# Decoder of two layers: fills as 32-bit words by chunk, first keys fetched on ScalarE's queue, recurrence begun on half a chunk, input products late in their half chunk

**Profile.** How to read it: one execution, slowest core, us unless ns; L and a number is a source line. 1 busy time by engine, 2 the same in 40 slices (tenths; PEclk the granted TensorE clock), 3 DMA queues, 4 the chain that set the end, 5 groups by cost and what they waited for, 6 DMA issues and landing times.

```text
span 1591.9 us, 49074 instructions
## 1 busy us (share of the span) xinstructions
PE 1529.6 (96%) x20210; PEld 1055.7 (66%) x20210; DVE 821.7 (52%) x2568; ACT 595.8 (37%) x2778; POOL 38.1 (2%) x60
## 2 busy tenths in 40 slices
PE   5498799999999999999999999999999999999998
PEld 4365267766777776767777777776766667666555
DVE  6746734387751179665212555753464433633264
ACT  1133151624237732422777555212522235322220
POOL 1100000000000000000000000000000000000000
PEclk9699789999999999999999998999989999999999
DMA  7324100110000020000001131000000010000100
GB/s 215 68 88 85 31 2 1 24 36 3 2 2 3 12 41 9 2 2 2 9 4 30 62 103 30 1 1 2 16 2 2 15 36 2 2 2 19 31 1 14
DMA packets 45472, 40.23 MB, mean 25 GB/s; under 512 B 9723, under 2 KB 44486, under 8 KB 45254
## 3 DMA queue, kind: packets, MB, share of 16 engines
q1 hardware_dynamic: 45254, 37.11, 9.9%
HBM read 25.81 MB, written 10.80 MB: 23 GB/s over the span
## 4 chain that ended last, share of the span: by engine, by line
PE 91%; DVE 6%; DMA 1%; issue 1%; ACT 0%; SPq 0%; DVEq 0%; ACTq 0%
PE b L509 20%; PE b L528 12%; PE b L1583 8%; PE b L1363 7%; PE b L1635 6%; PE b L993 5%; PE b L964 4%; PE b L734 4%; PE b L909 3%; PE b L690 3%; DVE mx L918 3%; PE b L1244 3%; PE b L1219 2%; PE b L451 2%; PE b L645 2%; PE b L493 1%
## 5 line engine op out<-in xcount | busy, mean ns | idle before, releaser
L509 PEld LDWEIGHTS b<-hp,whp 128*128 128x128 f16 x12276 | 481.0, 96 | 251.0 <-ACT hp L554 147.9
L509 PE MATMUL b<-hp,whp 128*128 128x2 f16 x12276 | 534.4, 165 | 2.0 <-DVE hp L560 0.8
L560 DVE TENSOR_TENSOR hp<-hist,hp 128x4 f16<-128x4 f32 x1023 | 165.7, 162 | 494.2 <-ACT hist L555 484.5
L554 ACT ACTIVATE hp<-b 128x4 f16<-128x4 f32 x1024 | 178.8, 175 | 536.6 <-PE b L509 525.0
L528 PE MATMUL b<-whp 128*128 128x512 f16 (+7 forms) x1038 | 256.0, 348 | 0.0
L918 DVE TENSOR_REDUCE mx<-b 128x1 f32<-128x512 f32 (+3 forms) x304 | 188.2, 657 | 5.4 <-PE b L912 4.8
L978 ACT ACTIVATE vp<-b 128x512 f32<-128x512 f32 x288 | 170.6, 603 | 25.0 <-PE b L967 13.3
L555 ACT ACTIVATE hist<-b 128x4 f32<-128x4 f32 x1024 | 178.8, 175 | 0.0
L1583 PE MATMUL b<-vp,heads 128*128 128x512 f16 x576 | 164.4, 379 | 0.0
L1363 PE MATMUL b<-we,xT 128*128 128x256 f32 x512 | 126.6, 391 | 0.0
L909 PE MATMUL b<-heads 128*128 128x512 f16 (+3 forms) x384 | 112.8, 332 | 7.1 <-DVE mx L918 3.7
(11 more groups left out here) (202 smaller groups left out, 1594.6 us busy)
## 6 DMA issues: line engine op xcount, KB each, us to landing
x_qs<-qx_scr SPq DMA_DIRECT2D x48, 128.0 KB
qx_scr<-xq_pair SPq DMA_DIRECT2D x16, 256.0 KB, 2.1
heads<-q_scr SPq DMA_DIRECT2D x24, 128.0 KB, 4.4
heads<-k_scr SPq DMA_DIRECT2D x48, 64.0 KB, 2.5
x<-in_x SPq DMA_DIRECT2D x8, 256.0 KB, 6.1
we<-in_L_ffn_We SPq DMA_DIRECT2D x2, 1024.0 KB
q_scr<-tail SPq DMA_DIRECT2D x8, 256.0 KB, 3.3
k_scr<-tail SPq DMA_DIRECT2D x8, 256.0 KB, 2.2
```

Source lines behind the costliest of these rows:

```text
L509: return pe.matmul(self.z(t)[:, m], self.w.whp[:, a, k, m * P:(m + 1) * P], self.g.hp16[:, (t - 1) % 2, part, k, :], start=False, stop=Tru ...
L554: act.activation(self.g.hp16[:, t % 2, 0], self.z(t), ACT.Tanh, scale=1 / LIFT).then_inc(self.s["hi_ready"], 1)
L560: v.tensor_tensor(self.g.hp16[:, t % 2, 1], self.g.hist[:, :, :, t % (4 * HALF)], self.g.hp16[:, t % 2, 0], ALU.subtract).then_inc(self.s[ ...
```

**Old kernel.**

| what | us |
|---|---|
| median of three runs | 1586.08 (1584.55 to 1588.29) |
| profiled execution's own time | 1593.49 |
| its span | 1591.9 |
| TensorE busy | 1529.6 (96%) |
| TensorE busy from 40 to 60 us | 0.00 |
| granted clock 180 to 200, 200 to 220 us | 0.50, 0.75 |
| filler matmuls (L528) from 300 to 500 us, from 1100 to 1500 us | 44.3, 110.9 |
| steps (L554) up to 400, from 400 to 430 us | 124, 22 |
| steps from 430 to 460, from 1010 to 1050 us | 0, 0 |

**Reference program.**

```python
x = x + self_attention(layernorm(x))        # causal, 16 heads of 16
x = x + cross_attention(layernorm(x), ctx)  # 77 context tokens, masked
x = x + linear_experts(layernorm(x))        # 8 experts of 256x256, top 2
x = x + recurrence(layernorm(x))            # over the 1024 tokens:
...                                         #   h = tanh(x_t @ Wi.T + bi + h @ Wh.T + bh)
x = x + cross_attention(layernorm(x), ctx)  # second weights, with biases
x = x + gated_experts(layernorm(x))         # shared part and 16 experts, top 4
```

**Patch.** The fills of the padded tiles are written as 32-bit words, and those of the keys chunk by chunk; the fill of the values covers only the columns that stay one. The keys of chunk 0 are fetched from ScalarE's queue, ahead of other loads. Chunk 1 to 3 of layer norm and projections get ranks behind the other work of chunk 0. `start` makes the input products of one half chunk and waits for its two tiles; the twelve pieces of each later half chunk come at steps 100 to 123 of the half chunk before, two steps apart, where they came from step 16 on, eight steps apart. The third norm's rank is 45 in place of 60, ahead of the experts' 50.

```diff
-        self.piece_at = {HALF * (h - 1) + 16 + 8 * i + (1 - parity): (h, parity, m, k, i)
-                         for h in range(2, NH) for i, (parity, m, k) in enumerate(self.pieces)}
+        self.piece_at = {HALF * (h - 1) + 100 + 2 * i + (1 - parity): (h, parity, m, k, i)
+                         for h in range(1, NH) for i, (parity, m, k) in enumerate(self.pieces)}
...
-        st.add("pe", "start", self.start, 1, 6.0, lambda i: rank)
+        st.add("pe", "start", self.start, 1, 3.0, lambda i: rank)
...
     def start(self, pe, _):
-        pe.wait_ge(self.norm.s["stored"], 4)
+        pe.wait_ge(self.norm.s["stored"], 2)
...
-        for h in range(2):
-            for parity, m, k in self.pieces:
-                last = self.inject(pe, h, parity, m, k, first=h == 0 and m == 0 and k == 0)
+        for parity, m, k in self.pieces:
+            last = self.inject(pe, 0, parity, m, k, first=m == 0 and k == 0)
         last.then_inc(self.s["started"], 1)
...
-        if h in (3, 4):
+        if h == 3:
             act.wait_ge(self.s["started"], 1)
-        if h >= 5:
-            act.wait_ge(self.s["injected"], h - 4)
+        if h >= 4:
+            act.wait_ge(self.s["injected"], h - 3)
...
-        self.proj = Projection(st, "qk", 2 * KD, xT, [(c, w, ln) for c in range(NK)], block, rank, room.pair)
+        self.proj = Projection(st, "qk", 2 * KD, xT, [(c, w, ln) for c in range(NK)], block, lambda c: AHEAD * c + 10, room.pair)
...
-        st.add("sp", "self_load_k", self.load_k, NK, 7.5, lambda c: rank(c) + 0.21, after=8.0)
+        st.add("act", "self_load_k0", lambda act, _: self.load_k(act, 0), 1, 7.0, lambda _: rank(0) + 0.21, after=6.0)
+        st.add("sp", "self_load_k", lambda sp, i: self.load_k(sp, i + 1), NK - 1, 7.5, lambda i: rank(i + 1) + 0.21,
+               after=8.0, behind=[("self_load_k0", lambda i: 1)])
...
+               behind=[("self_highest", lambda i: i - FIRST_BANKS + 1)])
...
-        sp.wait_ge(self.w.s["ks_ones"], 2 * B)
+        sp.wait_ge(self.w.s["ks_ones"], B * (c + 1))
...
-        v.memset(self.layers[layer].ks.rearrange("p b h t -> p (b h t)"), 0.0).then_inc(self.s["zeroed"], 1)
+        v.memset(self.layers[layer].ks_words, 0.0).then_inc(self.s["zeroed"], 1)
...
-            v.memset(self.qs[:, half * (i - 1):half * i].rearrange("p h n -> p (h n)"), 1.0).then_inc(self.s["oned"], 1)
+            v.memset(self.qs[:, half * (i - 1):half * i].rearrange("p h n -> p (h n)").bitcast(F32), ONES16
+                     ).then_inc(self.s["oned"], 1)
...
-        ln3 = ChunkNorm(st, "n3", lambda i: (experts.s["mixed"], (E0 + 1) * (i + 1)), tile_rank(0, 60),
+        ln3 = ChunkNorm(st, "n3", lambda i: (experts.s["mixed"], (E0 + 1) * (i + 1)), tile_rank(0, 45),
...
-                v.memset(attn.qs[:, H // 2 * i:H // 2 * i + H // 2].rearrange("p h n -> p (h n)"), 0.0
-                         ).then_inc(s["qs_zeros"], 1)
-            elif i < 6:
-                b, half = (i - 2) // 2, (i - 2) % 2
-                v.memset(attn.ks[:, b, H // 4 * half:H // 4 * (half + 1)].rearrange("p h n -> p (h n)"), 1.0
-                         ).then_inc(s["ks_ones"], 1)
...
+                v.memset(heads[:, 8192 + 2048 * (i - 3):8192 + 2048 * (i - 2)], 0.0).then_inc(s["qs_zeros"], 1)
             else:
-                v.memset(wx1.one_row[:], 1.0).then_inc(s["row_in"], 1)
+                c, b = (i - 5) // B, (i - 5) % B
+                v.memset(heads[:, 4096 * b:4096 * (b + 1)].rearrange("p (r t) -> p r t", r=H // 2)[
+                    :, :, P * c:P * (c + 1)], ONES16).then_inc(s["ks_ones"], 1)
...
-            if i < 2:
-                v.memset(attn.va[:, NT // 2 * i:NT // 2 * (i + 1)].rearrange("p t w -> p (t w)"), 1.0
+            if i == 0:
+                v.memset(attn.va[:, :, 0:H * VW].rearrange("p t (h w) -> p t h w", w=VW)[:, :, :, DH], 1.0
                          ).then_inc(s["va_ones"], 1)
+            if i == 1:
+                v.memset(attn.va[:, :, H * VW:VP], 1.0).then_inc(s["va_ones"], 1)
```

More of the change, by code:

```diff
@@ L312 @@
 MASKED = -65504.0
+FIRST_BANKS = 3
+AHEAD = 200
+ONES16 = (1 + 0x3C00 / 2 ** 23) / 2 ** 7
 def tile_of(j):
@@ L470, in __init__ @@
         self.pieces = [(parity, m, k) for parity in range(2) for m in range(KD) for k in range(KD + 1)]
-        self.piece_at = {HALF * (h - 1) + 16 + 8 * i + (1 - parity): (h, parity, m, k, i)
-                         for h in range(2, NH) for i, (parity, m, k) in enumerate(self.pieces)}
-        self.clear_at = {HALF * (h - 1) + 2 + parity: (h, parity) for h in range(2, NH) for parity in range(2)}
+        self.piece_at = {HALF * (h - 1) + 100 + 2 * i + (1 - parity): (h, parity, m, k, i)
+                         for h in range(1, NH) for i, (parity, m, k) in enumerate(self.pieces)}
+        self.clear_at = {HALF * (h - 1) + 2 + parity: (h, parity) for h in range(1, NH) for parity in range(2)}
         st.ops["pe"]["idle"] = self.idle
-        st.add("pe", "start", self.start, 1, 6.0, lambda i: rank)
+        st.add("pe", "start", self.start, 1, 3.0, lambda i: rank)
         st.add("act", "tanh", self.tanh, S, 0.14, lambda i: rank, after=(0.086, 0.135), chain=lambda i: 0.0)
@@ L517, in hi @@
             h, parity = self.clear_at[t - 2]
-            pe.wait_ge(self.s["zeroed"], 2 * (h - 2) + parity + 1)
+            pe.wait_ge(self.s["zeroed"], 2 * (h - 1) + parity + 1)
         pe.wait_ge(self.s["hi_ready"], t)
@@ L817, in __init__ @@
         of_block = lambda n: rank(self.units[self.blocks[n][0]][0])
-        st.add("pe", "self_v", self.make_v, 2 * NH * KD, 0.43, lambda i: chunk_of_tile(i // KD) + 0.095,
+        st.add("pe", "self_v", self.make_v, 2 * NH * KD, 0.43, lambda i: AHEAD * (i // KD // TC) + 10.095,
                opens=lambda i: ("self_v", i // KD) if i % KD == 0 else None)
-        st.add("act", "self_vkeep", self.keep_v, 2 * NH, 0.38, lambda j: chunk_of_tile(j) + 0.12,
+        st.add("act", "self_vkeep", self.keep_v, 2 * NH, 0.38, lambda j: AHEAD * (j // TC) + 10.12,
                closes=lambda j: ("self_v", j))
-        st.add("sp", "self_load_q", self.load_q, NK, 5.0, lambda c: rank(c) + 0.21, after=8.0)
-        st.add("sp", "self_load_k", self.load_k, NK, 7.5, lambda c: rank(c) + 0.21, after=8.0)
+        st.add("sp", "self_load_q", self.load_q, NK, 4.4, lambda c: rank(c) + 0.21, after=8.0)
+        st.add("act", "self_load_k0", lambda act, _: self.load_k(act, 0), 1, 7.0, lambda _: rank(0) + 0.21, after=6.0)
+        st.add("sp", "self_load_k", lambda sp, i: self.load_k(sp, i + 1), NK - 1, 7.5, lambda i: rank(i + 1) + 0.21,
+               after=8.0, behind=[("self_load_k0", lambda i: 1)])
         st.add("pe", "self_first", self.first_pass, len(self.items),
                lambda i: self.items[i][2] * (0.0535 * self.items[i][4] + 0.01) + 0.06 * self.items[i][2] * self.is_diagonal(i),
-               lambda i: chunk_of_tile(self.items[i][0]) + 0.22, opens=lambda i: ("self_first", i))
+               lambda i: chunk_of_tile(self.items[i][0]) + 0.22, opens=lambda i: ("self_first", i),
+               behind=[("self_highest", lambda i: i - FIRST_BANKS + 1)])
         st.add("v", "self_highest", self.highest, len(self.items),
@@ L999, with __init__ @@
 class CrossAttention:
-    def __init__(self, st, name, layers, chunks, xT, scr, rank, room, first):
+    def __init__(self, st, name, layers, chunks, xT, scr, rank, room, first, later):
         self.st, self.g, self.name, self.layers, self.chunks = st, st.g, name, layers, chunks
@@ L1022, in __init__ @@
         early = lambda i: layers[i].early
-        st.add("v", name + "_zero", self.zero, 2, 1.2, early, behind=first)
-        st.add("v", name + "_one", self.one, 4, lambda i: (0.4, 1.0, 1.0, 0.4)[i], lambda i: early(i // 3), behind=first)
+        st.add("v", name + "_zero", self.zero, 2, 1.4, early, behind=first)
+        st.add("v", name + "_one", self.one, 4, lambda i: (0.5, 1.2, 1.2, 0.5)[i], lambda i: early(i // 3), behind=first)
         st.add("pe", name + "_k", self.make_k, 2 * KD, 0.6, lambda i: early(i // KD), opens=lambda m: (name + "k", m))
@@ L1029, in __init__ @@
         st.add("sp", name + "_keep_k", self.keep_k, 2 * KD, 0.7, lambda i: early(i // KD), after=4.0)
-        st.add("sp", name + "_rows_k", self.rows_k, 2, 5.2, early, after=4.0)
-        st.add("sp", name + "_load_k", self.load_k, 2 * B, 3.8, lambda i: early(i // B), after=5.0)
+        st.add("sp", name + "_rows_k", self.rows_k, 2, 5.2, early, after=4.0, behind=later)
+        st.add("sp", name + "_load_k", self.load_k, 2 * B, 3.8, lambda i: early(i // B), after=5.0, behind=later)
         st.add("pe", name + "_v", self.make_v, 2 * B, 0.9, lambda i: early(i // B), opens=lambda i: (name + "v", i),
@@ L1708, in all_layers @@
         wx0, wx1 = Weights(), Weights()
-        wx0.wq, wx0.wo, wx0.ks, wx0.vc = (sb("x_wq", [P, KD, D]), sb("x_wo", [P, KD, D]),
-                                          sb("x_ks", [P, B, H, M2], F16)[:], sb("x_vc", [P, B, VP])[:])
```

(56 more changed lines are left out.)

**After the run.** The kernel now needs 3.2% less time.

The kernel takes 1536.96 us (1527.62 to 1542.55, 4 runs), against 1587.18 us (1584.55 to 1590.94) for the kernel before: 50 us less, a ratio of 0.9676 with a 95% interval of 0.9621 to 0.9731. The profiled execution took 1542.55 us with a span of 1540.8 us.

What follows compares the result with a forecast made beforehand. The prediction took TensorE's planned order to bound the kernel, and summed 1586 - 20 (start) - 35 (fillers) - 5 (clock) = 1526 us, range 1475 to 1565.

Steps and rivals of the forecast that it cites:

- a gain must come from idle time, the clock or fillers: Whole kernel: TensorE is busy 96% of the span, 256.0 us of that fillers, so only these three can give time.
- The start, 20 us: Opening key fills: at about half cost, first score maxima come 20 to 30 us before 81.77; 20 us counted.
- The recurrence's start near 235 us: First recurrence step: two fewer expert tiles and half the input products start it 20 us earlier, near 235 instead of 277.8.
- The stops, and 35 us of fillers: Recurrence standstills, 430-460 and 1010-1050 us: 70 us not gained outright; a third of 110.9 us fillers (1100-1500) goes, about 35.
- The clock, 5 us: Lowered TensorE clock after idle time: less of it was expected to save 5 us.
- The other side of the forecast: Recurrence at steps 228 and 740: late, packed pieces make it wait as long as before, 1592 us; slower given 0.05.

**Why the prediction was right.**

**The main cause.** Most of the gain, 33 of the 50 us, comes from the input products of a half chunk standing late in the half before, and close together; the other 17 are idle time saved in the start. TensorE's order holds fillers wherever no work is ready between two steps, 256.0 us in the kernel before. With the first of these products at step 16 of a half, the recurrence had to wait at step 144 for inputs of the next chunk, from 424 to 465 us. With them at step 100 it runs on through that stretch, is further along later, and fillers fell to 205.3 us. Putting only this back, with all else of the change kept, took the time from 1536.96 to 1570.07 us and the fillers to 258.5 us. Two thirds of those 33 us are the lateness: with the products from step 16 but two steps apart the kernel took 1559.38 us. Why closeness gives the other 11 stays open.

**That a gain must come from idle time, the clock or fillers** was right, and the account closes on it: fillers -50.7 us, idle time -14.2 us, other work +13.8 us, together the -51.1 us of the spans.

**The start, 20 us.** The forecast had the key fills at half their cost, the first maxima 20 to 30 us earlier, and 20 us saved. The fills went from 13.9 to 7.3 us, the maxima from 81.77 to 61.79 us, the near end of that range, and idle time fell by 14.2 us. What holds the maxima now is a load for the second layer's keys, whose products stand ahead of the first scores; the prediction did not have it. With the fills, the first key fetch and the new ranks alone, the kernel took 1571.29 us, 17 us less than before and all of it idle time (47.9 against 62.3 us) within 3 us. The term was slightly too large.

**The recurrence's start near 235 us** came at 229 us. The sum gave it no term of its own, and that held: when it waited for all of chunk 0 again it started 18 us later, and the kernel took 1543.38 us, 6 us more, which the intervals do not tell from nothing. With the products early, from step 16, a first step 20 us earlier gave 1 us.

**The stops, and 35 us of fillers.** The prediction said that the 70 us of stops are not gained outright, since TensorE is full in them, and pay only through fillers, a third of the 110.9 us between 1100 and 1500 us. That the gain comes through fillers was right. Their busy time fell by 50.7 us, but that counts overlap with the matmuls behind them; from start to start they fell by 39.7 us, so the size was nearly right. The place was not: in the changed kernel the fillers between 1100 and 1500 us are 85.9 us, 25.0 fewer, and the other half of the 50.7 us went earlier, with the largest fall between steps 256 and 383, from 43.2 to 18.0 us. That the total came near 35 us is in part luck. Which work took the place of which filler was not traced; that a recurrence further ahead leaves fewer of them is read from the sums of the variants.

What stands against the gain, and was not in the sum, are the matmuls of the linear experts. Those of chunk 1, 128 of them, ran one after the other in the kernel before, while the recurrence stood still; now they run two at a time between parts of a step. In the kernel before they took 0.22 us each, in the changed one 0.26 us each, at granted clock 1.00 in both. Over all 512 it is 8.5 us more from start to start (117.7 to 126.2 us), and other work than these, the steps' matmuls and the fillers is 6 us less. The 13.8 us by which all other work rose as busy time is 2.7 us counted by starts.

**The clock, 5 us.** The mean granted clock of the two profiled executions is 0.969 and 0.974. The stretch from 40 to 60 us, in which TensorE had no work before, was granted 0.50, the 1.2 GHz level throughout; now it has 8.99 us of work there and is granted 0.66, that level for a part only. The four executions of the changed kernel range from 1542.55 us at 0.974 to 1527.62 us at 0.982, so a term of 5 us is of a size that the clock can have, but no run isolates what the change makes of it.

**The other side of the forecast**, that the recurrence would wait as long at steps 228 and 740 as before and all be given back, was half borne out: there is no wait at step 228, but from 1018 to 1057 us it waits at step 740, 40 us against 48 before. The gain stands all the same, because the recurrence comes out of that wait, at 1057 us as before, 84 steps further along.

**What was not foreseen** is that the last step came 77 us earlier and the end only 51 us. The order puts chunk 2's gated experts, 25 us, between the last step and the last chunk's chain, and that chain still leaves TensorE to 45.3 us of fillers, as it did before (44.3). With the experts' rank moved behind the next chunk's cross attention and nothing else changed, the kernel took 1513.99 us: 23 us of the missing 26.

**What to carry to other kernels.**

When an engine is busy 96% of the time, ask how much of that is padding between the steps of a serial chain: here 256.0 us, and the gain is what moves real work into it. A consumer that is ahead earns nothing if it asks for its next input early; place each use of a later stage's output as late as the chain allows before making the chain start sooner. Here a first step 20 us earlier gave 1 us while the early use was kept, and moving the use late gave 33 us. And the time that is saved ahead of the chain counts by itself: 17 us of idle time. Look again at the end once the chain is shorter, for an order that was harmless before can now stand between the chain's last step and the rest.

**What the runs showed of the hardware that was not expected.**

The same fp32 expert matmul costs 0.22 us in a run of 32 (7.10 us) and 0.27 us in a pair between the small f16 matmuls of a step (0.54 us), at granted clock 1.00. In all kernels here where the recurrence passed step 144 without stopping, the 512 of them took 146.1 to 150.3 us of busy time, and 126.1 to 139.5 us where it stopped. Counted from start to start, without the overlap, it is 124.4 to 126.2 us and 117.7 to 121.3 us. What in the pair costs the 0.05 us stays open.

A DMA that is issued from a queue of its own still shares the engines with the others. From the changed kernel's DMA issues between 34 and 60 us (out<-in engine op xcount, KB each, median us to landing):

```profile
DMA  9918999999999999999999999999999999999600
...
heads<-q_scr SPq DMA_DIRECT2D x6, 128.0 KB, 5.0
heads<-k_scr ACTq DMA_DIRECT2D x12, 64.0 KB, 8.0
```

The first key fetches took 8.0 us from issue to landing, in a stretch in which the 16 DMA engines are at 90% or more in nearly every slice, against 2.4 us for the same twelve in the kernel before. They landed earlier all the same, the last at 51.2 us in place of 70.7, since they were issued from 36 to 41 us instead of 62 to 68. The Trainium skill, "DMA: Bandwidth & Descriptors", section "Issuing engines are not separate DMA queues", says that transfers issued by different engines run on the same 16 DMA engines and interleave, so that issuing from two saves only the issuing time; the longer landing fits the first part, and no run here measures the second. No run here moved the key fetch alone, so its own worth stays open.
